# Four norms' roots taken together, a shorter first maximum, pair sums from PSUM, and the turned rows summed on VectorE, in a new order

**Profile.** How to read it: one execution, slowest core, us unless ns; L and a number is a source line. 1 busy time by engine, 2 the same in 40 slices (tenths; PEclk the granted TensorE clock), 3 DMA queues, 4 the chain that set the end, 5 groups by cost and what they waited for, 6 DMA issues and landing times.

```text
span 1021.3 us, 24268 instructions
## 1 busy us (share of the span) xinstructions
PE 901.0 (88%) x7420; PEld 722.0 (71%) x7420; DVE 928.9 (91%) x3675; ACT 729.0 (71%) x2242; POOL 714.6 (70%) x499
## 2 busy tenths in 40 slices
PE   7777999999899999989999999899899988999886
PEld 6556777777777777777777777777777777777674
DVE  3698999999999999999999999999999999999973
ACT  2664777777777777777777777777777777777343
POOL 1467478787777887777778787777787777779530
PEclk8999899999999999999999999999999999999795
DMA  5000000000000000000000000000000000000000
GB/s 149 7 6 7 6 3 5 7 7 9 10 10 9 2 9 9 10 10 9 10 7 4 10 10 9 10 9 10 3 8 10 10 9 9 5 1 4 4 4 14
DMA packets 20400, 11.21 MB, mean 11 GB/s; under 512 B 3888, under 2 KB 20016, under 8 KB 20144
## 3 DMA queue, kind: packets, MB, share of 16 engines
q1 hardware_dynamic: 19024, 8.08, 2.9%
q10 hardware_dynamic: 1248, 1.57, 0.5%
HBM read 7.54 MB, written 2.10 MB: 9 GB/s over the span
## 4 chain that ended last, share of the span: by engine, by line
POOL 43%; DVE 40%; issue 8%; PE 6%; ACT 2%; DMA 0%; DVEq 0%; ACTq 0%; POOLq 0%
POOL b_sum L1042 25%; DVE b_w L1302 12%; DVE b_crest L1261 5%; POOL b_cand L1063 4%; DVE b_ctop L1267 4%; POOL b_cand L1053 4%; DVE b_ctop L1255 4%; DVE b_cg L1309 4%; POOL a_qkt L1032 3%; DVE b_w L1285 3%; POOL abc_r L1021 3%; POOL b_cand L1060 2%; DVE a_rope L1192 2%; POOL d_r L1026 1%; DVE a_nmax L1197 1%
## 5 line engine op out<-in xcount | busy, mean ns | idle before, releaser
L1042 POOL TENSOR_TENSOR b_sum<-b_sim 128x1024 f32<-128x1024 f32 x224 | 495.0, 2226 | 73.6 <-DVE b_w L1302 73.6
L1302 DVE SCALAR_TENSOR_TENSOR b_w<-b_sum,b_thr 128x1024 f32<-128x1024 f32 x224 | 301.2, 1346 | 0.0
L457 PE MATMUL H<-const,b_w 128*128 128x128 f32 x2048 | 275.9, 279 | 11.9 <-DVE b_w L1302 11.9
L457 PEld LDWEIGHTS H<-const,b_w 128*128 128x128 f32 x2048 | 234.3, 144 | 43.5 <-issue 22.9
L1032 POOL TENSOR_TENSOR a_qkt<-a_rope 128x256 f32<-128x256 f32 x32 | 51.6, 1613 | 158.6 <-DVE a_rope L1192 158.6
L869 ACT ACTIVATE c_p<-SC,c_nmax 128x128 f32<-128x128 f32 (+3 forms) x512 | 110.7, 352 | 14.1 <-DVE c_nmax L1340 14.1
L782 ACT ACTIVATE a_p<-SC,a_nmax 128x128 f32<-128x128 f32 x256 | 69.8, 384 | 36.7 <-DVE a_nmax L1197 36.7
L751 ACT ACT_TABLE_LOAD x64 | 82.1, 1283 | 1.1
L467 PE MATMUL PT<-up_sb,b_cg 128*128 128x128 f32 x512 | 66.7, 283 | 0.8 <-DVE b_cg L1309 0.8
L448 PE MATMUL H<-b_xst,down_t 128*128 128x128 f32 x512 | 67.4, 275 | 0.0
L467 PEld LDWEIGHTS PT<-up_sb,b_cg 128*128 128x128 f32 x512 | 62.7, 195 | 2.3 <-issue 1.1
(11 more groups left out here) (177 smaller groups left out, 2235.5 us busy)
## 6 DMA issues: line engine op xcount, KB each, us to landing
a_x<-in_x_dram SPq DMA_DIRECT2D x32, 64.0 KB, 2.0
out_dram<-d_out SPq DMA_DIRECT2D x32, 64.0 KB, 1.8
a_ctx<-in_ctx_dram SPq DMA_DIRECT2D x64, 8.0 KB, 1.6
raw<-in_L_ffn_wq_dram ACTq DMA_DIRECT2D x1, 1024.0 KB, 6.4
a_ctx<-in_ctx_dram SPq DMA_DIRECT2D x32, 32.0 KB, 1.9
a_ctx<-in_ctx_dram SPq DMA_DIRECT2D x32, 16.0 KB, 1.6
raw<-n_L_ffn_expert_down_dram SPq DMA_DIRECT2D x1, 512.0 KB, 5.2
up_sb<-in_L_ffn_expert_up_dram SPq DMA_DIRECT2D x1, 512.0 KB, 5.1
```

The costliest lines, as they stand in the source:

```text
L457: last = pe.matmul(H[:, c * P:(c + 1) * P], b_w[:, h % NW, c * P:(c + 1) * P], ident, start=(h == 0 and c % 4 == 0), stop=(h == EH - 1), i ...
L1042: pool.tensor_tensor(b_sum[:, (len(THERE) * t + k) % NS, :].rearrange("p (i j) -> p i j", j=NKEY), b_sim[:, t % 2, 2 * h, :].unsqueeze(2). ...
L1302: dve.scalar_tensor_tensor(b_w[:, h % NW, :], of, b_thr[:, t % 2, h:h + 1], of, ALU.is_ge, ALU.mult)\
```

**Timings so far.**

| what | value |
|---|---|
| median of 3 runs | 1020.98 us (1019.07 to 1021.61) |
| profiled execution: own time, span | 1023.08 us, 1021.3 us |
| VectorE (DVE) busy | 928.9 us, 91% |
| TensorE (PE) busy | 901.0 us, 88% |
| ScalarE (ACT) busy | 729.0 us, 71% |
| GpSimd (POOL) busy | 714.6 us, 70% |
| chain that ended last, by engine | POOL 43%, DVE 40%, issue 8%, PE 6%, ACT 2% |
| mean granted clock of TensorE | 0.972 |

**Reference program.**

```python
x = x + A_attention(layernorm(x), ctx)        # q, k turned by cos/sin, 16 heads of 8
x = x + B_experts(layernorm(x))               # below
x = x + C_attention(layernorm(x), ctx)        # keys of head h: every s-th, s in 1,2,4,8
x = x + D_int8(layernorm(x))                  # absmax per row, round, int product

def B_experts(x):                             # HEADS=8, K=16, NUM_KEYS=32
    x_norm = x * rsqrt(mean(x * x) + 1e-5) * norm_w
    q = (x_norm @ wq).reshape(B, T, 8, 2, 128)
    sim = einsum('bthpd,hkpd->pbthk', q, keys)          # 2 x 32 per head
    s1, i1 = top_k(sim[0], 16); s2, i2 = top_k(sim[1], 16)
    all_scores = s1[..., :, None] + s2[..., None, :]
    final_scores, pk = top_k(all_scores, 16)            # the 16 best pair sums
    hidden = gelu(x_norm . down[idx]) * relu(final_scores)
    return hidden . up[idx]
```

**Modification.** The diff has 1,446 lines; most of them are the new places in PSUM with their waits, and the new orders. Its core:

- The mean and variance of A, B, C and D lie beside one another, so one VectorE operation adds epsilon for all four, one GpSimd operation takes the four roots, and one VectorE operation makes the three shifts. The four belong to tiles t+1, t, t-2 and t-4. B's factor for its double norm moves into the weights.
- D's centring moves from VectorE to ScalarE.
- The sum of the turned rows (`rotated_a`) moves from GpSimd to VectorE.
- The first of the two maxima of the candidates reads 38 columns (30 pair sums and 8 sums made again by `first_again`) and not 94.
- The pair sum that VectorE makes reads one operand from PSUM and writes to a buffer of its own.
- All PSUM banks are assigned anew, and each engine's pieces stand in a new order.

```diff
-            def rotated_a(t):                                        # on GpSimd
-                pool.wait_ge(S["a_rope_ready"], t + 1)
...
+            def rotated_a(t):                                        # on VectorE
+                dve.wait_ge(S["a_rope_ready"], t + 1)
+                wait(dve, S["a_score"], GROUPS * (t - 1))
+                dve.tensor_tensor(a_qkt[:, t % 2, :], a_rope[:, t % 2, 0:2 * P], a_rope[:, t % 2, 2 * P:4 * P], ALU.add)\
+                    .then_inc(S["a_qk_ready"], 1)
...
+            def variances(t):
...
+                dve.tensor_tensor(variance[:, t % 2, lo:hi], mean_var[:, t % 2, lo:hi, 1], epsilon[:, lo:hi], ALU.add)\
+                    .then_inc(S["variances_ready"], 1)
+            def shifts(t):
...
+                    dve.wait_ge(S["rstd_ready"], t + 2)
+                    dve.scalar_tensor_tensor(shift[:, t % 2, lo:hi], mean_var[:, t % 2, lo:hi, 0], -1.0,
+                                             rstd[:, t % 2, lo:hi], ALU.mult, ALU.mult).then_inc(S["shifts_ready"], 1)
...
+            def centred_d(t):                                        # now on ScalarE
+                act.wait_ge(S["d_aggr"], t + 1)
+                wait(act, S["d_s1"], t - 1)
+                normalise(d_y[:, t % 2, :], x3[:, t % NX3, :], -1.0, mean_var[:, t % 2, 3, 0:1]).then_inc(S["d_y_ready"], 1)
...
+            def first_again(t):
+                dve.wait_ge(S["b_t1"], t + 1)
+                top = b_top[:, :, :].rearrange("p (h a) k -> p h a k", a=2)
+                dve.tensor_tensor(b_cand[:, :, NCAND:NCAND + TOP // 2], top[:, :, 0, :],
+                                  top[:, :, 1, 0:1].to_broadcast([P, EH, TOP // 2]), ALU.add).then_inc(S["b_again_ready"], 1)
             def pairs_first(t):
-                dve.wait_ge(S["b_cand_ready"], t + 1)
+                dve.wait_ge(S["b_pairs_ready"], 3 * t + 1)
+                dve.wait_ge(S["b_again_ready"], t + 1)
                 for h in range(EH):
-                    last = dve.max(b_ctop[:, h, 0:8], b_cand[:, h, :])
+                    last = dve.max(b_ctop[:, h, 0:8], b_cand[:, h, 2 * NKEY:NCAND + TOP // 2])
...
             def pair_sums_here(t, h):
                 dve.wait_ge(S["b_sim_ready"], t + 1)
-                place_of_weights(t, h)
+                sim = sim_at.rearrange("p (h k) -> p h k", k=NKEY)
                 dve.tensor_tensor(
-                    b_w[:, h % NW, :].rearrange("p (i j) -> p i j", j=NKEY),
-                    b_sim[:, t % 2, 2 * h, :].unsqueeze(2).to_broadcast([P, NKEY, NKEY]),
+                    b_here[:, t % 2, HERE.index(h), :].rearrange("p (i j) -> p i j", j=NKEY),
+                    sim[:, 2 * h, :].unsqueeze(2).to_broadcast([P, NKEY, NKEY]),
                     b_sim[:, t % 2, 2 * h + 1, :].unsqueeze(1).to_broadcast([P, NKEY, NKEY]),
                     ALU.add).then_inc(S["b_here_ready"], 1)
```

The end of VectorE's new loop, where the roots are waited for, and GpSimd's new loop:

```diff
+                at(s - 4, mean_c)
+                at(s - 2, mean_b)
+                if s - 2 < TILES + 4:
+                    variances(s - 2)
+                at(s - 3, pairs_second)
+                if s - 2 < TILES + 2:
+                    shifts(s - 2)
+                at(s - 3, threshold)
...
+                at(s - 3, pairs_of_first)
+                at(s - 3, pairs_of_second)
+                at(s - 3, pair_sums, 3)
+                if s - 2 < TILES + 4:
+                    roots(s - 2)
+                at(s - 3, pair_sums, 4)
+                at(s - 3, pair_sums, 6)
+                at(s - 3, pair_sums, 7)
+                at(s - 2, pairs_of_largest)
+                at(s - 2, pair_sums, 0)
+                at(s - 2, pair_sums, 1)
+                at(s - 2, pair_sums, 2)
```

More of the change, by code:

```diff
@@ L31 @@
 BLOCKS = [(0, 2, 7), (2, 2, 4), (4, 4, 2)]
-NCAND = 2 * NKEY + sum(a * b for _, a, b in BLOCKS)
+NPAIR = sum(a * b for _, a, b in BLOCKS)
+NCAND = 2 * NKEY + NPAIR
 EPS = 1e-5
+EPS_B, FACTOR_B = EPS * EPS / (1.0 + EPS), (1.0 + EPS) ** -0.5
 QMAX = 127.0
@@ L85, in early, with together @@
             eng.wait_ge(S[signal], value)
+    def together(t):
+        of = [i for i, r in enumerate((t + 1, t, t - 2, t - 4)) if 0 <= r < TILES]
+        return of[0], of[-1] + 1
     def sofar(t):
@@ L131, in build @@
         rhs_q = sb("rhs_q", [P, P])
-        neghalf = sb("neghalf", [P, 3])
+        neghalf = sb("neghalf", [P, 4])
+        epsilon = sb("epsilon", [P, 4])
         neground = sb("neground", [P, 1])
@@ L136, in build @@
         unused = sb("unused", [P, 2])
+        mean_var = sb("mean_var", [P, 2, 4, 2])
+        variance = sb("variance", [P, 2, 4])
+        rstd = sb("rstd", [P, 2, 4])
+        shift = sb("shift", [P, 2, 3])
         a_x = sb("a_x", [P, NX, P])
@@ new lines, in _ @@
+            warm(4, by=("tr_copied", 8))
+            warm(4, by=("tr_copied", 8))
+            rows_a(1, by=("a_ot_ready", 1))
+            warm(4, by=("tr_copied", 8))
+            rows_b(0, by=("a_ht_ready", 1))
+            project_a(1, by=("xct_ready", 2))
+            values_a(1, by=("b_xst_ready", 1))
+            similarities(0, by=("a_ptcopy", 3))
+            warm(4, by=("tr_copied", 8))
+            scores(1, by=(("a_exp", 2), ("b_here_ready", 1), ("c_kbd_ready", 1)))
+            warm(4, by=("tr_copied", 8))
@@ L683, in _ @@
-            values_a(3, by=("a_ot_ready", 3))
-            experts(1, 3)
-            experts(1, 4)
-            for s in range(5, STEPS):
-                at(s - 5, queries_c)
-                at(s - 6, output_rows_c)
+            values_c(0, by=("a_ptcopy", 12))
+            feed_forward(0, by=("a_ptcopy", 11))
+            output_rows_a(2, by=("a_o_ready", 3))
+            for s in range(5, STEPS):
+                at(s - 3, output_a)
+                at(s - 6, weights_c, 0)
+                at(s - 4, hidden, 0)
+                at(s - 6, weights_c, 1)
+                at(s - 6, weigh_c, 0)
+                at(s - 4, hidden, 1)
+                at(s - 2, rows_a)
+                at(s - 3, rows_b)
+                at(s - 3, keys_c)
+                at(s - 6, weigh_c, 1)
+                at(s - 2, project_a)
+                at(s - 3, similarities)
+                at(s - 4, experts, 0, (0,))
+                at(s - 8, rows_d)
+                at(s - 4, experts, 0, (1,))
+                at(s - 5, rows_c)
+                at(s - 6, output_rows_c)
+                at(s - 5, queries_c)
+                at(s - 6, output_c)
+                at(s - 4, experts, 1)
+                at(s - 2, values_a)
+                at(s - 2, scores)
+                at(s - 4, experts, 2)
+                at(s - 4, experts, 3)
+                at(s - 2, weights, 0)
+                at(s - 2, weights, 1)
+                at(s - 5, scores_c)
+                at(s - 2, weigh, 0)
+                at(s - 2, weights, 2)
+                at(s - 2, weigh, 1)
+                at(s - 4, experts, 4)
+                at(s - 2, weights, 3)
+                at(s - 2, weigh, 2)
@@ L992, in _ @@
-                at(s - 3, load_table, ACT.Exp)
                 at(s - 2, take_similarities)
+                at(s - 7, take_rows_d)
+                at(s - 4, take_rows_c)
+                at(s - 5, take_output_c)
+                at(s - 4, take_queries_c)
+                at(s - 1, spread_keys_a)
+                at(s - 1, take_values_a)
         @block.gpsimd
@@ L1059, in candidates, with pairs_of_first, pairs_of_second @@
                     two = top[:, :, 1, 1:1 + nj].unsqueeze(2).to_broadcast([P, EH, ni, nj])
-                    pool.tensor_tensor(to, one, two, ALU.add)
+                    last = pool.tensor_tensor(to, one, two, ALU.add)
                     to0 += ni * nj
+                last.then_inc(S["b_pairs_ready"], 1)
+            def pairs_of_first(t):
+                sim = b_sim[:, t % 2, :, :].rearrange("p (h a) k -> p h a k", a=2)
+                top = b_top[:, :, :].rearrange("p (h a) k -> p h a k", a=2)
+                pool.tensor_tensor(b_cand[:, :, 0:NKEY], sim[:, :, 0, :], top[:, :, 1, 0:1].to_broadcast([P, EH, NKEY]),
+                                   ALU.add).then_inc(S["b_pairs_ready"], 1)
+            def pairs_of_second(t):
                 pool.wait_ge(S["b_t2"], t + 1)
+                top = b_top[:, :, :].rearrange("p (h a) k -> p h a k", a=2)
                 pool.tensor_tensor(b_cand[:, :, NKEY:2 * NKEY], b_rest[:, :, :],
-                                   top[:, :, 0, 0:1].to_broadcast([P, EH, NKEY]), ALU.add).then_inc(S["b_cand_ready"], 1)
+                                   top[:, :, 0, 0:1].to_broadcast([P, EH, NKEY]), ALU.add).then_inc(S["b_pairs_ready"], 1)
             roots(-1)
-            rotated_a(0)
             roots(0)
-            rotated_a(1)
             pair_sums(0, 0)
             pair_sums(0, 1)
+            pairs_of_largest(0)
+            pairs_of_first(0)
             pair_sums(0, 2)
-            candidates(0)
+            pairs_of_second(0)
             pair_sums(0, 3)
             roots(1)
-            rotated_a(2)
             pair_sums(0, 4)
```

(157 more changed lines are left out.)

579 lines of the change are left out of this document (197 added, 382 removed).

**After the run.** The edit saved 3.5% of the run time.

The changed kernel took 985.29 us (median of 4 runs, 980.24 to 987.86) against 1020.46 us for the kernel before in the same comparison: a ratio of 0.965, with a 95% interval of 0.9609 to 0.9691.

A forecast was written before the change was run, and what follows sets the result against it. The prediction took VectorE to bound the kernel: 1.64 us removed per tile, less the added sums of 0.42 and about 0.21, net 1.0 us or 32 us in all, gave 1021 - 32 = 989 us; it predicted 988, between 968 and 1012.

The forecast's parts named there:

- D's centring: VectorE work per tile, moved to ScalarE: predicted to take 0.28 us off VectorE.
- the turned rows' sum: 256-column sum added to VectorE: predicted to cost 0.42 us per tile, an estimate from the 128-column and 1024-column rows.
- TensorE's 91%: TensorE's busy share of the steady stretch; new waits of VectorE or TensorE could end at 1063 us; slower: 0.13.
- The removed work: VectorE's work taken off per tile: predicted at 1.64 us, before the added operations.
- three variance additions: On VectorE, four additions become one of four columns: predicted to save 3 x 0.15 = 0.46 us per tile.
- two shifts: On VectorE, three shifts become one: predicted to save 2 x 0.21 = 0.43 us per tile.
- The shorter first maxima: VectorE's eight first maxima read 38 columns and not 94: predicted to save 0.47 us per tile.
- the small sum: Sum of 64 columns added to VectorE: predicted to cost about 0.21 us per tile.
- 23.8 us before the shift: VectorE's wait for the shared root before the shift of C: a good part could go, but not counted as gain.
- 13.3 us before the first maxima: VectorE's wait for the candidates: a good part could go, but not counted as gain.
- new waits: Waits from the new order and PSUM banks: assumed to eat what the covered waits, about 37 us before, give.
- The pair sum from PSUM: VectorE's 1024-column pair sum only changes its source to PSUM: counted as nothing.

**Why the time fell by 3.5%, and where the prediction's sum was off.**

**The main cause.** The kernel went from 1020.46 to 985.29 us because VectorE, which bounds it, has less idle time and a little less work in every round: a round of one tile went from 29.36 to 28.01 us, of which 0.7 to 0.8 us are waits that are gone and about 0.6 us are work. Over the profiled run the idle time of VectorE fell by 21.5 us and its busy time by 14.0. Three parts of the new order were undone one at a time, and each alone costs more than the whole gain: with the shifts put ahead of the second maxima, so that VectorE waits for the root again, the kernel took 52 us more, with the turned rows' sum back on GpSimd 73 us more, and with VectorE's pair sum read from SBUF again 94 us more.

**The forecast of 988 us, between 968 and 1012, came true partly by luck.** The limit that it named was right. The sum behind it, 1021 less 32 us of work, with the waits counted as nothing, was not: the profiled run lost 14.0 us of work and 21.5 us of waits.

**Which engine bounds.** The prediction named VectorE, busy for 239.5 of 250 us, and counted its time one to one. That held as far as it was tested: three added maxima, about 14.6 us of work, made the changed kernel about 10 us slower, and the intervals of the two ratios reach up to the full 14.6. TensorE's 91%, taken as the danger, was a small one: it rose to 94.6% of the stretch and the time fell, but the two waits of VectorE that grew most, before the reciprocal of C's sums and before the rotation, together by 11.9 us, are both waits for TensorE.

**The removed work was sized too large.** The prediction took 1.64 us off per tile and added 0.63, a net of 1.0 us and 32 us in all. Measured were about 0.6 us per tile in the steady part, 14.0 us in the run. The term that was too large is the small operations: three variance additions at 0.15 us each and two shifts at 0.21, 0.89 us together. Records of VectorE overlap. From start to start the four additions took 0.30 us and the one that replaces them takes 0.08; the three shifts took 0.38 and the one takes 0.11; so they gave 0.22 + 0.27 = 0.49 us. D's centring likewise gave 0.19 us and not 0.28 (the 128-column operation before the next one starts). The shorter first maxima were sized right: eight over 38 columns take 0.81 us from start to start, eight over 94 took 1.27. The added work was sized too large by its records as well: the turned rows' sum takes 0.33 us from start to start and not 0.42, the small sum 0.14 and not 0.21. By the spacings the net is 1.14 - 0.47 = 0.67 us. The turned rows' sum is held up by GpSimd in a few tiles (its record has a median of 408 ns, a mean of 482 and a longest of 1771), which takes 0.07 us of that away again.

**The waits were sized too small.** The prediction saw 23.8 us before the shift and 13.3 us before the first maxima, and let new waits eat all of it. Both nearly vanished (to 4.0 and 0.0 us), and the new ones took only about 12 us (33.1 us gone, 21.5 net). So the sum of 989 us was near the measured 985 because one term was too large by 18 us and the other too small by 21. That the two errors cancel is luck, and the total is no proof of the split.

**Made alone, the pieces gave little or nothing.** With the short maximum alone the kernel before took 1014.16 us, 1.0% less, and gained it from the wait for the candidates, since the added small sum ran into GpSimd and cost 13.4 us of records for 15.3 saved. With the root alone covered, by moving one head's weights ahead of the shifts, it became 1.25% slower: 21.5 of the 23.8 us turned into waits of 14.0 us for a buffer that TensorE had not read and 14.4 us for the projection. The changed kernel gives the pair sum its own buffer and leaves 5.6 us and not 4.1 for the projection, and there the covered wait is worth more than its length: uncovered, it is 33 us longer and the kernel 52 us slower.

**The pair sum from PSUM was the step that the prediction counted as nothing.** Its own time did hardly change, 40.8 us before and 38.7 after. But in the old order the sum stood where GpSimd waited for the turned rows (158.6 us of such idle time on GpSimd in the run), and in the new order GpSimd has three pair sums running at that moment. With both operands in SBUF the sum takes 2276 ns on average and not 1209, and the sum of the turned rows behind it 1971 and not 482. These longer records are 81.8 of the 94 us. TensorE, which has to wait for them, then runs at a granted clock of 0.50 for some 6 us of a round, and its slower products add 14.8 us of waiting before the maxima of A's scores. The source is what lets the sum lie over GpSimd's work. How many of the 35 us each part would give in an order laid out anew for it stays open, since the parts that were tested were undone or made alone within a fixed order. D's centring on ScalarE, the root of D taken with the others and the new places in PSUM were not tested by themselves.

**What to carry to other kernels.**

Price a removed or added small operation by the start-to-start spacing on the timeline and not by its mean record. Before an operation is placed beside another engine's work, look at where its operands lie: here operations of VectorE with two SBUF operands and GpSimd's sums held each other up, and moving one operand to PSUM was worth 94 us, more than any work saved. In a tightly laid order try the parts together; one covered wait alone may only move, and grow.

**What the runs showed of the hardware.**

**VectorE and GpSimd take turns.** VectorE's 1024-column weights, with two operands in SBUF, take 1.27 us undisturbed and 2862 ns on average where GpSimd's sums lay over them. A 256-column sum took 0.41 us in the changed kernel, 1.84 us with the shifts put earlier and 2.12 us with the pair sum before it taken from SBUF. In the other direction GpSimd's 1024-column sum takes 1.9 us alone and 3.03 when it starts just after such an operation of VectorE has begun, about 1.13 us more. The wait lies inside the record, so it counts as busy time: VectorE, with one operation less, was busy for 980.3 us and not 914.9. The pair sum with one operand in PSUM shows no such growth over GpSimd's sums: its 32 records in the changed kernel lie between 1206 and 1226 ns. Nor do the maxima over 32 columns (165 to 184 ns) or the reductions of A's scores from PSUM (649 to 692 ns). In the changed kernel GpSimd bears more of these waits than before, its sums going from 2226 to 2505 ns on average, and it is no longer on the chain that ended last. The Trainium skill, page "SBUF — State Buffer", section "Who interferes with whom", states the same: a VectorE instruction with two SBUF inputs contends with a GpSimd instruction that reads SBUF, one with at most one SBUF input and outside the two-port performance modes does not, and the shared pair of ports is an exclusive lock. The numbers above agree with that rule.

**A collision spreads to the operations behind it.** The SBUF operand added 34.1 us to its own operation and 47.7 us to the next one. The swap of the shifts, a wait of 33 us, brought 18 us of longer records; that they grew because everything behind the shifts moved against GpSimd's sums is the likely reading and was not tested by itself.

**TensorE's clock falls when its work stalls.** With the pair sum from SBUF, TensorE was busy for 0.91 us of the 3 us from 508 to 511, and from 511 to 517 us its granted clock was 0.50 (1.2 GHz); the same products took 1.22 us there and 0.70 us at 1.00. The mean granted clock of that run was 0.920, and 0.971 in the changed kernel.

**Records of VectorE overlap by some 0.08 us** where the next operation does not wait for a result: a 128-column operation has a record of 0.28 us and its successor starts after 0.20, and one of 1024 columns has 1.27 us and its successor starts after 1.19. The addition for A, with a record of 0.12 us, has no such overlap; behind it stands the addition for C, whose input was ready only at 500.81 us.
